# Expert sums moved into the second layer's cross attention, which is regrouped into 64-key blocks

## The diff under test

The stage that summed the experts' results is removed. Its fetches are issued from GpSimd's steps of the cross attention, four for a tile and up to two tiles ahead. VectorE's pipeline is one step deeper: it adds a tile's four fetched rows, takes that tile's mean and variance, and GpSimd raises that one column to the power -1/2. The rounding of the six pieces of feed-forward weights goes to VectorE's and ScalarE's first steps.

The attention holds only the 64 keys that a query can see. Scores of a tile are two units of eight heads, 128 queries by 64 keys a head, so a unit has as many elements as a group of four heads had before. They come from eight matmuls on quarters of the array in place of four (`tile_position`); the keys are spread by four ScalarE copies with a per-row scale instead of by GpSimd. Two heads share one transpose of probabilities; the values are placed by half. The steps of all engines are put in a new order, and the loops of GpSimd, VectorE and ScalarE in this stage are written out in full. Columns of two weight matrices are permuted on the host to fit, and the mask and the row selector change shape.

```diff
...
+    share = keep["share"] = keep["room"].sbuf("share", [P, TILES, TOP])
+    slot_list = keep["slot_list"] = keep["room"].sbuf("slot_list", [P, PICKS], I32)
+    keep["lowered_rows"] = lowered_rows
...
-
...
-                for n, (t, k) in enumerate(order_of):
-                    dve.wait_ge(fetched_in[n % RING], (n // RING + 1) * DMA)
-                    if n >= TOGETHER:
-                        dve.wait_ge(taken, n - TOGETHER + 1)
-                    nc.vector.scalar_tensor_tensor(x[:, t, :], fetched[n % RING][:], share[:, t, k:k + 1], x[:, t, :],
-                                                   ALU.mult, ALU.add).then_inc(taken, 1)
-                    if n % 8 == 7 and n // 8 < len(to_round) + 1:
-                        round_weights(n // 8 + 1)
-                dve.wait_ge(taken, len(order_of))
-                for t in range(TILES):
-                    moments.gather(dve, t)
-                moments.finish(dve)
...
-    STACK = P // PAD
-    GROUPS = HEADS // STACK
-    assert GROUPS == 4
+    QUARTER = SEQ // D
+    UNITS, UNIT_HEADS = P // SEQ, CD * QUARTER
+    UNIT_PAIRS, PAIRS = UNIT_HEADS // 2, HEADS // 2
+    assert UNITS * UNIT_HEADS == HEADS
...
+        fetched = [[sb(f"fetched{u}_{k}", [P, DIM]) for k in range(TOP)] for u in range(2)]
...
-        k_apart = both(sb, "k_apart", [P, HEADS, P])
-        v1 = both(sb, "v1", [P, HEADS, PAD])
-        scaled, probs = both(sb, "scaled", [P, STACK, P]), both(sb, "probs", [P, STACK, P])
-        top = sb("top", [P, STACK])
-        probs_t = [sb(f"probs_t{g}", [P, STACK, P]) for g in range(GROUPS)]
-        y_t = sb("y_t", [P, GROUPS, P])
+        q_t, k_apart = both(sb, "q_t", [P, CD, P]), both(sb, "k_apart", [P, QUARTER, CD, P])
+        v_apart = both(sb, "v_apart", [P, PAIR, PAIRS, 2 * PAD])
+        scaled = both(sb, "scaled", [P, UNIT_HEADS, SEQ])
+        probs = both(sb, "probs", [P, UNIT_HEADS, SEQ])
+        top = sb("top", [P, UNIT_HEADS])
+        probs_t = both(sb, "probs_t", [P, UNIT_PAIRS, P])
...
-        score, probs_bank = both(ps, "score", [P, STACK, P]), ps("probs_turned", [P, STACK, P])
...
-            deviations.on_gpsimd(pool)
+            def fetch(t):
+                u = t % 2
+                for k in range(TOP):
+                    if t >= 2:
+                        pool.wait_ge(taken, (t - 2) * TOP + k + 1)
+                    pool.indirect_dma_start(fetched[u][k][:], None, lowered_rows,
+                                            bass.IndirectOffsetOnAxis(ap=slot_list[:, t * TOP + k:t * TOP + k + 1], axis=0)
+                                            ).then_inc(fetched_in[u][k], DMA)
+
+            def raise_power(t):
+                pool.wait_ge(deviations.var_ready, t + 1)
+                nc.gpsimd.tensor_tensor(deviations.rstd[:, t:t + 1], deviations.var_eps[:, t:t + 1], keep["half_power"][:],
+                                        ALU.pow).then_inc(deviations.rstd_ready, 1)
+
+            fetch(0)
...
-            def step(back, front, ahead):
+            def step(back, ahead):
                 if ahead:
                     t, u = ahead
-
+                    pool.wait_ge(xt_ready, t + 1)
                     nc.gpsimd.tensor_copy(latent_now[u][:], latent[:, t, :]).then_inc(latent_ready, 1)
-                if front:
-                    t, u = front
-                    pool.wait_ge(made_kept, t + 2)
-                    for c in range(CD):
-                        shape = [P, CHUNK_HEADS, P]
-                        last = nc.gpsimd.tensor_tensor(k_apart[u][:, c * CHUNK_HEADS:(c + 1) * CHUNK_HEADS, :],
-                                                       k_t[u][:, c, :].unsqueeze(1).to_broadcast(shape),
-                                                       head_rows[:].unsqueeze(2).to_broadcast(shape), ALU.mult)
-                    last.then_inc(k_apart_ready, 1)
                 if back:
                     make_decay(*back)
                 if ahead:
                     make_power(*ahead)
 
-            staggered(pool, step, 3, order, 3)
+            fetch(1)
+            for newest in range(TILES + 3):
+                step(*((t, t % 2) if 0 <= t < TILES else None for t in (newest - 3, newest - 1)))
+                if newest < TILES:
+                    raise_power(newest)
+                if newest + 2 < TILES:
+                    fetch(newest + 2)
...
+            def round_first(m):
+                rounding.clip(dve, m % 2, to_round[m][0]).then_inc(clipped_ready, 1)
+
+            def round_rest(m):
+                dve.wait_ge(halves_ready, m + 1)
+                rounding.subtract_here(dve, m % 2).then_inc(above_ready, 1)
+                dve.wait_ge(above_ready, m + 1)
+                rounding.add(dve, m % 2, to_round[m][1]).then_inc(rounded, 1)
+                dve.wait_ge(rounded, m + 1)
+
+            def combine(t, u):
+                for k in range(TOP):
+                    dve.wait_ge(fetched_in[u][k], (t // 2 + 1) * DMA)
+                    nc.vector.scalar_tensor_tensor(x[:, t, :], fetched[u][k][:], share[:, t, k:k + 1], x[:, t, :],
+                                                   ALU.mult, ALU.add).then_inc(taken, 1)
+                    dve.wait_ge(taken, t * TOP + k + 1)
+                dve.sem_inc(stats_carry, 1)
+                order(nc.vector.bn_stats(moments.stats[:, t, :], x[:, t, :]))
+                dve.sem_inc(stats_carry, 1)
+                order(nc.vector.bn_aggr(keep["moments"][:, t, :], moments.stats[:, t, :]))
+                nc.vector.tensor_scalar(deviations.var_eps[:, t:t + 1], keep["moments"][:, t, 1:2], LN_EPS, None,
+                                        ALU.add).then_inc(deviations.var_ready, 1)
+
             def shift(t, u, g):
-                n = t * GROUPS + g
+                n = t * UNITS + g
                 dve.wait_ge(probs_ready, n + 1)
-                dve.wait_ge(scores_ready, n + 1)
-                nc.vector.scalar_tensor_tensor(scaled[g % 2][:], score[g % 2][:], SCALE,
-                                               unseen.to_broadcast([P, STACK, P]), ALU.mult, ALU.add
+                dve.wait_ge(scores_ready, t + 1)
+                nc.vector.scalar_tensor_tensor(scaled[g][:], score[g][:].rearrange("p c i n -> p (c i) n"), SCALE,
+                                               unseen.to_broadcast([P, UNIT_HEADS, SEQ]), ALU.mult, ALU.add
                                                ).then_inc(scores_read, 1)
                 dve.wait_ge(scores_read, n + 3)
-                order(nc.vector.tensor_reduce(top[:], scaled[g % 2][:], AX_X, ALU.max))
-                nc.vector.tensor_tensor(scaled[g % 2][:], scaled[g % 2][:], top[:].unsqueeze(2).to_broadcast([P, STACK, P]),
+                order(nc.vector.tensor_reduce(top[:], scaled[g][:], AX_X, ALU.max))
+                nc.vector.tensor_tensor(scaled[g][:], scaled[g][:], top[:].unsqueeze(2).to_broadcast([P, UNIT_HEADS, SEQ]),
                                         ALU.subtract).then_inc(shifted_ready, 1)
...
-            def step(done, back, front, ahead):
+            def step(done, back, front, ahead, early):
+                if back:
+                    shift(*back, 0)
+                if done:
+                    divide(*done)
                 if ahead:
                     t, u = ahead
                     dve.wait_ge(xt_ready, t + 1)
+                    dve.wait_ge(deviations.rstd_ready, t + 1)
                     deviations.normalise(xn[u][:], t).then_inc(xn_ready, 1)
                 if back:
                     shift(*back, 1)
-                if done:
-                    divide(*done)
-                if back:
-                    for g in range(2, GROUPS):
-                        shift(*back, g)
+                if early:
+                    combine(*early)
                 if done:
                     add_tile(*done)
-                if front:
-                    shift(*front, 0)
-
-            staggered(dve, step, 4, order, GROUPS + 2)
+
+            round_first(0)
+            round_first(1)
+            for newest in range(TILES + DEPTH - 1):
+                step(*((t, t % 2) if 0 <= t < TILES else None for t in range(newest - DEPTH + 1, newest + 1)))
+                if newest < len(to_round):
+                    round_rest(newest)
+                if newest + 2 < len(to_round):
+                    round_first(newest + 2)
             moments.finish(dve)
...
             def exps(t, g):
-                act.wait_ge(shifted_ready, t * GROUPS + g + 1)
-                nc.scalar.activation(probs[g % 2][:], scaled[g % 2][:], ACT.Exp).then_inc(probs_ready, 1)
+                act.wait_ge(shifted_ready, t * UNITS + g + 1)
+                nc.scalar.activation(probs[g][:], scaled[g][:], ACT.Exp).then_inc(probs_ready, 1)
+
+            def spread_keys(u, quarters):
+                for i in quarters:
+                    last = nc.scalar.activation(k_apart[u][:, i, :, :], k_made, ACT.Copy, scale=quarter_rows[:, i:i + 1])
+                return last
 
```

(183 more changed lines are left out.)

67 lines of the change are left out of this document (14 added, 53 removed).

## What the kernel has to compute

```python
# end of the experts: 16 experts, the best 4 of each token
topv, topi = jax.lax.top_k(xf @ gate_inp.T, 4)
w = softmax(topv)
x = x + sum(w[:, k] * expert[topi[:, k]](layernorm(x)) for k in range(4))

def _L1_xattn_ref(q, latent_kv, Wq, Wkv_expand, Wout):      # q = layernorm(x): (32, 64, 256)
    qp = q @ Wq.T
    k, v = jnp.split(latent_kv @ Wkv_expand.T, 2, axis=-1)   # (32, >=64, 256) each
    ...                                                      # 16 heads of 16 features
    scores = jnp.einsum('bhqd,bhkd->bhqk', qh, kh) * inv_sqrt_d
    scores = jnp.where(causal, scores, jnp.finfo(scores.dtype).min)   # key <= query, so keys 0..63
    attn = jax.nn.softmax(scores, axis=-1)
    out = jnp.einsum('bhqk,bhkd->bhqd', attn, vh)
    return out.transpose(0, 2, 1, 3).reshape(b, sq, H) @ Wout.T
x = x + _L1_xattn_ref(layernorm(x), ctx_512, ...)
```

## Where the time went without the edit

| | before |
|---|---|
| time, median of 3 runs | 2897.7 us (2895.13 to 2903.94) |
| time of the profiled execution | 2892.84 us |
| span of the profile | 2891.1 us |
| PE (TensorE) busy | 2444.2 us (85%) |
| DVE (VectorE) busy | 2221.8 us (77%) |
| ACT (ScalarE) busy | 1425.7 us (49%) |
| POOL (GpSimd) busy | 1609.5 us (56%) |

### Its profile

One profiled execution on the slowest core, in us unless ns is written; L12 is line 12 of the kernel. 1 busy time (PEld: TensorE's weight loads), 2 busy tenths in 40 slices (PEclk: granted clock), 3 DMA queues, 4 the chain that ended last, 5 costly groups with the idle time before them and its releaser, 6 DMA issues. The chain is left out here.

```text
span 2891.1 us, 50438 instructions
## 1 busy us (share of the span) xinstructions
PE 2444.2 (85%) x15369; PEld 1304.0 (45%) x15369; DVE 2221.8 (77%) x3992; ACT 1425.7 (49%) x2759; POOL 1609.5 (56%) x1109
## 2 busy tenths in 40 slices
PE   7999599999999999999789974999970688688754
PEld 4444132222222232222256663999860355366643
DVE  6888677877888787877589957888866688577677
ACT  2111355555555555555334334888861344354455
POOL 1666577777777777777445532777767444200022
PEclk9999699999999999999878865999985899888866
DMA  5000001000000001000000004878853000000000
GB/s 174 1 0 0 23 25 32 22 22 22 22 22 22 22 22 32 23 22 11 0 1 0 0 15 179 276 260 265 264 154 95 8 0 0 1 1 0 1 8 22
DMA packets 57252, 149.77 MB, mean 52 GB/s; under 512 B 14624, under 2 KB 31072, under 8 KB 50912
## 3 DMA queue, kind: packets, MB, share of 16 engines
q0 software_dynamic: 14352, 88.49, 9.4%
q1 hardware_dynamic: 42832, 60.45, 7.1%
HBM read 119.74 MB, written 16.52 MB: 47 GB/s over the span
## 5 line engine op out<-in xcount | busy, mean ns | idle before, releaser
L943 ACT ACTIVATE xa0a_probs<-xa0a_score 128x512 f32<-128x512 f32 (+1 forms) x832 | 455.9, 598 | 412.5 <-PE xa0a_score L1036 411.7
L790 DVE TENSOR_REDUCE xa0a_part_max<-xa0a_wide 128x1 f32<-128x400 f32 (+1 forms) x1024 | 517.0, 565 | 159.9 <-PE xa0a_wide L1014 159.9
L741 POOL TENSOR_TENSOR xa0a_pool_added<-xa0a_pool_added,xa0a_probs 128x1024 f32<-128x1024 f32 x224 | 553.9, 2473 | 45.9 <-ACT xa0a_probs L943 31.9
L1047 PE MATMUL xa0a_value<-xa0a_probs,xa0a_values 128*64 128x512 f32 (+1 forms) x1664 | 443.1, 617 | 0.0
L1034 PE MATMUL xa0a_score<-xa0a_q_twice,xa0a_k_parts 128*128 128x512 f16 (+1 forms) x832 | 321.3, 386 | 10.7 <-ACT xa0a_probs L943 9.5
L1036 PE MATMUL xa0a_score<-xa0a_q_shift,xa0a_k_ones 128*128 128x512 f16 (+1 forms) x832 | 316.1, 380 | 0.0
L1034 PEld LDWEIGHTS xa0a_score<-xa0a_q_twice,xa0a_k_parts 128*128 128x128 f16 (+1 forms) x832 | 81.5, 98 | 357.7 <-ACT xa0a_probs L943 297.4
L741 POOL TENSOR_TENSOR xa0a_pool_added<-xa0a_probs 128x1024 f32<-128x1024 f32 x32 | 75.3, 2353 | 266.3 <-ACT xa0a_probs L943 266.3
L1869 PE MATMUL moep_made<-moep_x_t,moep_in_hi 128*128 128x256 f16 x1316 | 199.2, 274 | 4.4 <-issue 2.8
L1732 POOL TENSOR_TENSOR moep_hidden_lo<-moep_hidden,moep_hidden_hi 128x256 f16<-128x256 f32 x141 | 139.1, 999 | 61.4 <-ACT moep_hidden_hi L1764 60.7
L1014 PE MATMUL xa0a_wide<-xa0a_k_parts,xa0a_q_twice 64*128 64x401 f16 (+1 forms) x512 | 142.6, 342 | 18.4 <-DVE xa0a_part_max L790 12.8
(11 more groups left out here) (352 smaller groups left out, 5720.8 us busy)
## 6 DMA issues: line engine op xcount, KB each, us to landing
xa_kv<-in_ctx SPq DMA_DIRECT2D x32, 384.0 KB
lowered_rows<-moep_result SPq DMA_DIRECT2D x47, 256.0 KB
xa0a_q_twice<-xa_queries SPq DMA_DIRECT2D x64, 128.0 KB, 2.3
xa0f_tall<-in_fold_tall SPq DMA_DIRECT2D x16, 384.0 KB, 3.3
xa0a_q_shift<-xa_queries SPq DMA_DIRECT2D x32, 128.0 KB, 2.2
keep_x<-in_x SPq DMA_DIRECT2D x4, 512.0 KB
token_rows<-moer_rows SPq DMA_DIRECT2D x16, 128.0 KB, 1.7
keep_w_gating<-in_w_gating SPq DMA_DIRECT2D x1, 2048.0 KB, 13.4
```

Of the source, the lines that this page charges most:

```text
L741: nc.gpsimd.tensor_tensor(pool_added[:], so_far[:], probs[(c + j) % SLOTS][:], ALU.add).then_inc(pool_adds, 1)
L790: nc.vector.tensor_reduce(part_max[:, i // 4, i % 4:i % 4 + 1], wide[(FILLS + i) % RING][:, 0:n], AX_X, ALU.max).then_inc(wide_read, 1)
L943: nc.scalar.activation(probs[slot][0:rows, half * HALF_Q:(half + 1) * HALF_Q], score[half][0:rows, :], ACT.Exp).then_inc(probs_ready, 1)
L1047: last = nc.tensor.matmul(value[half * D_C:(half + 1) * D_C, :], values[j][0:n, c, :], probs[(c + j) % SLOTS][0:n, half * HALF_Q:(half + 1 ...
```

## Forecast, written ahead of the run

TensorE and VectorE together were taken to bound the attention. Steps of 192 us, rounding 25 and filling and draining 38 sum to 255 us against 349, a gain of 94: 2804 us, range 2770 to 2843.

## Timing with the edit

New time over old: 0.9501, so faster.

| | before | after |
|---|---|---|
| time, median | 2899.2 us (2895.13 to 2903.94, 4 runs) | 2753.97 us (2749.89 to 2760.74, 4 runs) |
| time of the profiled execution | 2892.84 us | 2760.74 us |
| span of the profile | 2891.1 us | 2759.0 us |
| PE busy | 2444.2 us | 2392.2 us |
| DVE busy | 2221.8 us | 2143.8 us |

The ratio is 0.9501, with a 95% interval of 0.9475 to 0.9526: 145 us faster, where 94 were forecast.

A forecast was written before the change was run, and what follows sets the result against it.

The forecast's parts named there:

- The place of the gain: Expert sum through cross attention: 349 us would fall to 255 us, a gain of 94 us; other stages don't change.
- the length of a pipeline step: Cross attention: the chain from scores to next scores runs through TensorE and VectorE, 12 us a step, 192 us for 16 tiles.
- TensorE's 11 to 12 us a tile: Cross attention: TensorE's load a tile after losing half the transposes and some score columns; it would double to 23 at 0.51 clock.
- fewer score columns: Cross attention: TensorE loses some of the score columns, besides half the transposes; no separate size given.
- VectorE's share: Cross attention: two of four score groups go, 4.9 us a tile; added work replaces them, so VectorE stays near 11.5 us.
- What was put in: VectorE in the attention: four additions of 0.48 us, the tile's moments and waits, together some 4.5 to 5 us a tile.
- a group of scores that stays: VectorE's score passes in the attention: a group of four heads costs 0.69 + 0.69 + 1.08 = 2.46 us.
- Rounding, filling and draining: Rounding, about 25 us, lies open in the first steps; first fetches, filling and draining the pipeline cost some 38 us.
- The rival that was feared: Cross attention: waits keep TensorE's clock at 0.51, stretch about 370 us, kernel 2919 us; slower was given 0.04.

## Looking back

### Why the prediction was right in its direction and too small in its size

**The main cause.** The change pays twice in one place. The shorter 64-key attention with its new order of steps, with the sum left in its own stage, took 2826.8 us against 2899.2, a gain of 72 us. The sum moved into the old attention, with GpSimd's root of each tile's variance placed early in its queue, took 2848.5 us against 2896.6, a gain of 48 us. Together they gain 145 us, 25 more than 72 + 48. Of these 25, 17 show between the first fetch and the last tile of the attention, where the gains are 141.4 us against 74.7 + 49.5; the other 8 lie outside and are not more than the spread of the runs. The 17 us fit VectorE's room. In the old attention it waited 1.8 us a step for scores, in the new one 3.4 us for TensorE, and the additions with the tile's moments are (33.8 + 6.8 + 2.9 + 2.5) / 16 = 2.9 us of work. Over the 15 steps that follow the first finished tile, the sum, with the last of the rounding, stretched the old attention by 21.6 us (a mean step of 13.8 to 15.2 us) and the new one by 4.9 (9.7 to 10.0). The largest part of the 141.4 us is the head, from the first fetch to the first finished tile: it fell from 139.3 to 54.7 us, 85 us, as the first tiles are now attended while later rows are still being fetched. The other 57 us are the 15 steps.

**The place of the gain** was right: 141.4 of the 145 us came from the stretch between the first fetch and the last tile of the attention, and summing and attending, which hardly overlapped, now do.

**The step that failed is the length of a pipeline step.** It was taken as 12 us, by a chain of scores, shift (mask, maximum and subtraction), exponential, transpose and next scores that was named but not summed from rows. It measured 10.0 us, and 16 x 2 = 32 of the 47 us that were missed lie there. Both loads that stood behind the 12 us were put too high: TensorE's 11 to 12 us a tile measured 61.9 us in seven steps of the steady stretch, 8.8 a step, and VectorE's 11.5 measured 8.9. The chain itself exists. With the sum left in its own stage it runs from VectorE's division through the second unit's shift, ScalarE's exponential, TensorE's transposes, sums and next scores, the projections and the turning of y, back to the division, and it takes 10.0 us. With the sum in, a steady step is 9.9 to 10.6 us and VectorE's own work fills it too, with 0.2 us a step of waiting for TensorE, so there the two are not told apart.

TensorE's part of the step is short because the eight score matmuls work on quarters of the array and overlap: 1.09 us a tile, and 2.80 us when each matmul took all 128 rows and the two column halves came one after the other. That variant's step was 11.5 us and its time 2777.7 us against 2754.0, 24 us more, of which 18 show in the stretch. The prediction counted on fewer score columns in place of this, but the columns are as many as before, 128 records of 512 then and 256 of 256 now; TensorE's busy time with them fell from 66.8 to 19.3 us. The Trainium skill, TensorEngine Tiling (Array Packing), section Overview (The Solution), lists 64x64 as four independent tiles; the 1.09 us here agree, at 2.6 times less than the 2.80 us of the form with 128 rows and 64 columns.

**VectorE's share** was put at 11.5 us a tile; in a steady stretch of 71.3 us, seven steps, it was busy 62.4 us, 8.9 a step. What was put in came to 2.9 us of work where 4.5 to 5 with waits were estimated. And a group of scores that stays costs VectorE 0.68 + 0.69 + 0.73 = 2.1 us for its mask, maximum and subtraction, not 2.46. The subtraction had been long for a reason that the mean hid. Of before, the three passes on one shape (min, median and max ns):

```profile
L2095 DVE SCALAR_TENSOR_TENSOR xa_scaled<-xa_score,keep_unseen_qk x64: 676/692/693, 2266.8 to 2487.6; 128x512 f32<-128x512 f32 x64
L2099 DVE TENSOR_REDUCE xa_top<-xa_scaled x64: 685/686/687, 2267.5 to 2488.3; 128x4 f32<-128x512 f32 x64
L2100 DVE TENSOR_TENSOR xa_scaled<-xa_scaled,xa_top x64: 691/693/2157, 2268.2 to 2489.1; 128x512 f32<-128x512 f32 x64
```

The median is 0.693 us and the longest 2.157: in the timeline of before one subtraction of 2.15 us started 0.3 us into GpSimd's spreading of keys, two instructions that together last 4.2. When the old attention ran with the sum inside and the root behind the spreading, the spreading fell beside an idle VectorE, and the same subtraction took 0.692 us in the mean; with the root ahead VectorE worked beside it again, and the mean was 1.053:

```profile
L2097 DVE TENSOR_TENSOR xa_scaled<-xa_scaled,xa_top 128x512 f32<-128x512 f32 x32 | 22.1, 692 | 1.1
```

```profile
L2097 DVE TENSOR_TENSOR xa_scaled<-xa_scaled,xa_top 128x512 f32<-128x512 f32 x28 | 29.5, 1053 | 1.0
```

In the change ScalarE spreads the keys, and the mean is 0.726. The Trainium skill, SBUF — State Buffer, section Who interferes with whom, says that a VectorE instruction with two SBUF inputs contends with a GpSimd instruction that reads SBUF; the trace agrees, as the reduce, with one SBUF input, and the mask, whose other input is in PSUM, never exceed 0.693 us, though 29 of the 64 reduces ran beside the spreading.

VectorE is nonetheless not far from the limit: with one more reduce of 0.69 us in each step the step became 10.3 us and the time 2764.2 us, 10 more.

**Rounding, filling and draining** were put at 25 + 38 = 63 us. With the same ends the stretch took 349 - 141.4 = 207.6 us, of which 16 steps are 160, so 48 are left: 15 us less, the remainder of the miss. The first three of the 15 steps took 12.0 to 12.2 us each, 6 us more together than steady ones. How much of the 48 us is rounding and how much filling or draining was not separated.

**The rival that was feared**, a slow clock through new waits, did not come: the granted clock was 0.59 in the head, 0.95 over the 15 steps, where TensorE was busy 127.6 of 150.2 us, and 1.00 in the steady stretch. Its price of about 370 us was also too low by the prediction's own terms, as 16 steps of 23 us are 368 and the 63 us of rounding, filling and draining come on top: 431 us, a kernel of about 2980. A different way to be slower was real and was not seen: the place of a small instruction in a queue. With the sum in the old attention and the root of the variance behind GpSimd's key spreading, VectorE waited 10 us in each step, the mean granted clock fell to 0.78 in the steady part, and the kernel took 2963.6 us; with the root ahead it took 2848.5. In the change GpSimd no longer spreads keys, and over all 16 tiles VectorE's normalisation waited 0.2 us for the root.

**What stays open:** the 72 us of the attention alone join the 64-key form and the new order of steps. Only the scores on quarters (24 us) were taken out by themselves, and that run also changed the order of the eight matmuls; the order of the steps wasn't tried apart.

### What to carry to other kernels

Before estimating what moved work costs, sum the loop that closes a pipeline step from its rows, and ask how long each engine waits in it: here 2.9 us of work cost 0.3 us a step where VectorE waited 3.4, and 1.4 us where it waited 1.8. When a stage is dissolved into another one, look where its smallest dependent instruction lands in each in-order queue; here a root of 0.57 us behind a long wait turned a gain of 48 us into a loss of 64. A mean far above its median in one group of instructions can be a second engine in the way: look at which one ran beside the long ones before multiplying by the mean.

### What the runs showed of the hardware

Sixteen matmul records of 256 columns on four quarters of the array took 1.09 us, 68 ns each; over all rows, one column half after the other, 2.80 us, 175 ns each. The subtraction of 128x512 with two SBUF inputs took 0.69 us alone and up to 2.16 us beside GpSimd's spreading of keys, while a reduce of the same size took 0.69 us beside it too. A root on GpSimd over one column took 0.57 us in the steady steps, where over 16 columns it took 2.9 us.
